# A graph-network kernel on one core: attention weighing, the z gate's bank and the gates' low halves put in other places of the step

**Profile.** One profiled execution on the slowest core, in us unless ns is written; L12 is line 12 of the kernel. 1 busy time (PEld: TensorE's weight loads), 2 busy tenths in 40 slices (PEclk: granted clock), 3 DMA queues, 4 the chain that ended last, 5 costly groups with the idle time before them and its releaser, 6 DMA issues. The chain is left out here.

```text
span 622.7 us, 14938 instructions
## 1 busy us (share of the span) xinstructions
PE 566.6 (91%) x4922; PEld 505.7 (81%) x4922; DVE 459.2 (74%) x968; ACT 478.1 (77%) x1550; POOL 469.1 (75%) x338
## 2 busy tenths in 40 slices
PE   3564899999999999999999999999999999999995
PEld 2453888889898888888898888888898888888884
DVE  3683588787887878787887878787887878776444
ACT  2374696969787896969797897969697887959541
POOL 6948186978979696978979696978879696963150
PEclk9869699999999999999999999999999999999998
DMA  6919181826446281926345281917355371900000
GB/s 202 228 59 192 61 179 35 204 63 172 91 132 121 93 177 34 207 63 173 81 143 111 102 168 34 213 58 179 75 151 102 113 140 35 220 20 12 8 20 17
DMA packets 51532, 69.85 MB, mean 112 GB/s; under 512 B 4537, under 2 KB 38992, under 8 KB 47280
## 3 DMA queue, kind: packets, MB, share of 16 engines
q1 hardware_dynamic: 51504, 69.50, 46.1%
HBM read 48.32 MB, written 20.97 MB: 111 GB/s over the span
## 5 line engine op out<-in xcount | busy, mean ns | idle before, releaser
L539 ACT ACTIVATE prob<-prob,minus_max 128x128 f32<-128x128 f32 x512 | 198.2, 397 | 10.9 <-DVE minus_max L779 10.9
L418 POOL TENSOR_TENSOR prob<-prob,neg 128x1024 f32<-128x1024 f32 x64 | 157.9, 2467 | 5.0
L414 POOL TENSOR_TENSOR prob<-adj_t,we 128x1024 f32<-128x1024 f32 x64 | 124.0, 1938 | 14.1 <-PE ps_t L1096 9.4
L539 ACT ACTIVATION_READ_ACCUMULATOR prob<-prob,minus_max 128x1 f32 x512 | 100.2, 196 | 0.0
L779 DVE TENSOR_REDUCE minus_max<-prob 128x8 f32<-128x1024 f32 x64 | 77.7, 1215 | 1.2
L1096 PE MATMUL ps_t<-ident,prob 128*128 128x128 f32 x512 | 69.0, 278 | 2.0 <-ACT probT L550 2.0
L550 ACT ACTIVATE probT<-ps_t 128x512 f32<-128x512 f32 x128 | 69.0, 595 | 0.0
L737 DVE TENSOR_TENSOR prob<-ps_s,prob 128x1024 f32<-128x1024 f32 x48 | 57.8, 1203 | 14.1 <-PE ps_s L1007 14.0
L1096 PEld LDWEIGHTS ps_t<-ident,prob 128*128 128x128 f32 x512 | 57.6, 142 | 8.9 <-issue 3.4
L477 POOL TENSOR_TENSOR late<-ghn,late 128x512 f32<-128x512 f32 x15 | 24.3, 1619 | 39.2 <-issue 36.6
L1108 PE MATMUL ps_s<-probT,v_pad 128*32 128x128 f32 x1024 | 39.2, 278 | 14.9 <-ACT probT L550 14.9
(11 more groups left out here) (217 smaller groups left out, 1731.3 us busy)
## 6 DMA issues: line engine op xcount, KB each, us to landing
Q<-qk_dram SPq DMA_DIRECT2D x64, 256.0 KB, 4.4
qk_dram<-q_split SPq DMA_DIRECT2D x16, 512.0 KB, 2.8
qk_dram<-k_split SPq DMA_DIRECT2D x16, 512.0 KB, 3.5
K<-qk_dram SPq DMA_DIRECT2D x32, 256.0 KB, 7.5
K<-qk_dram SPq DMA_DIRECT2D x64, 128.0 KB, 8.0
xt<-in_x_dram SPq DMA_DIRECT2D x16, 256.0 KB, 4.1
adj_t<-in_adj_dram SPq DMA_DIRECT2D x16, 256.0 KB, 2.7
xr<-in_x_dram SPq DMA_DIRECT2D x16, 256.0 KB, 2.8
```

Of the source, the lines that this page charges most:

```text
L414: gp.tensor_tensor(prob[:, b], adj_t[:, parity, b].unsqueeze(1).broadcast_to([P, H, P]), we[:, :].unsqueeze(2).broadcast_to([P, H, P]), AL ...
L418: gp.tensor_tensor(prob[:, b], prob[:, b], neg[:, b].unsqueeze(1).broadcast_to([P, H, P]), ALU.add).then_inc(edge_made, 1)
L539: last = nc.scalar.activation(prob[:, b, h], prob[:, b, h], ACT.Exp, bias=minus_max[:, b, h:h + 1], accum_out=sums[:, b, h:h + 1])
```

**Starting point.**

| what | us |
|---|---|
| time, median of 3 runs (lowest to highest) | 627.23 (626.77 to 627.74) |
| the profiled execution, its own time | 624.51 |
| its span | 622.7 |
| busy: TensorE, ScalarE, GpSimd, VectorE | 566.6, 478.1, 469.1, 459.2 |
| one step in the middle (TensorE's first scores of the next group, start at 302.64 and 337.50) | 34.86 |
| wait of TensorE for the copies of the probabilities before weighing, 120 to 560 us: total, times, longest | 10.5, 13, 0.8 |
| wait of ScalarE for `y` before `c_hi`, same stretch: total, times, longest | 42.7, 13, 3.3 |
| one `y` half (VectorE, L881) and one `n_lo` (L862) | 0.48, 0.68 |
| granted TensorE clock in the middle steps, share of full speed | 1.00 |

**Computes.**

```python
h = relu(layernorm(x))
q, k, v = h @ W_q.T, h @ W_k.T, h @ W_v.T            # 8 heads of 16
scores = q @ k.T / 4 + adj * W_e[head]               # masked where adj == 0
x = x + (softmax(scores) @ v) @ W_o.T
h = relu(layernorm(x))
h1 = relu(bn1(conv1(h)))                             # 1 tap
x_conv = relu(h + bn2(conv2(h1)))                    # 17 taps
s = h @ w_se.T + b_se
A = exp(-squared_distance(s)) * adj
x_nmp = A @ relu(h @ w_msg.T + b_msg)
gi = concat(x_conv, x_nmp) @ w_ih.T + b_ih           # 3 x 128
gh = h @ w_hh.T + b_hh
r, z = sigmoid(gi_r + gh_r), sigmoid(gi_z + gh_z)
n = tanh(gi_n + r * gh_n)
x = x + (1 - z) * n + z * h
```

**Patch.**

- On TensorE, `weigh(2)` and `weigh(3)` stand behind the fifth pair tap and ahead of the next group's first scores; they stood behind the sixth tap and those scores. The product for `ghn` moves from between `pair_taps(0, 3)` and `flip(3)` to ahead of the transposes of `oT`, which stand before `weigh(0)`. In the gates the products with the high half of `n` come first, then those with the high half of `c`, then the low halves of `n` and of `c`.
- `ps_z` lies in bank 2, with `ps_ghn`; it lay in bank 7. The waits follow.
- On ScalarE, `nn` is taken behind `h1`, `n_hi` behind the copy for `aT`, and the exponential of the next group's first graph is cut in halves around `c_hi`.
- On VectorE, the multiplication for `aT` comes ahead of `add_edge(p, 0)`, `row_max(p, 0)` right behind it, `n_lo` behind the moments of `x2`, and the second z operation behind `h2_lo` of the next step. VectorE adds epsilon to the second layernorm's variance, which GpSimd did.
- On GpSimd, the second layernorm's power comes ahead of the first one's.

The diff, without the declaration of the new semaphore `one_z_made`:

```diff
@@ -182,7 +182,7 @@
         bank = [ps_s[:, i, :] for i in range(4)] + [ps_t[:, 0, :], ps_t[:, 1, :], ps6[:, :], ps7[:, :]]
         ps_av = bank[0]
         ps_scores = ps_t[:, 0:2, :], ps_s[:, 2:4, :], ps_s[:, 0:2, :], ps_s[:, 2:4, :]
-        ps_hT, ps_ghn = bank[0], bank[2]
+        ps_hT, ps_ghn, ps_z = bank[0], bank[2], bank[2]
         ps_outT, ps_spread, ps_wo = (bank[3],) * 3
         ps_qk = bank[1], bank[0]
         ps_adjT, ps_s3, ps_v = bank[4], bank[4], bank[5]
@@ -190,7 +190,7 @@
         ps_h2T, ps_msg = bank[6], bank[6]
         ps_even, ps_pairs = (bank[6][:, 0:G * HALF].rearrange("p (b m) -> p b m", b=G),) * 2
         ps_odd = bank[7][:, 0:G * (HALF + 2)].rearrange("p (b m) -> p b m", b=G)
-        ps_conv1, ps_dist, ps_nmp, ps_z = (bank[7],) * 4
+        ps_conv1, ps_dist, ps_nmp = (bank[7],) * 3
 
 
         ld_vec, ld_qk, ld_we, ld_w1, ld_w2, ld_c2 = (
...
@@ -456,7 +456,7 @@
                     for b in range(G):
                         count(gp, probT_full, t * (2 * G) + (2 * b + 2) if has(t) else 0)
                         edge(t + 1, b, 1 - q)
-                        if b == (1 if isinstance(t, int) and t == -1 else 2) and has(t + 2):
+                        if b == 1 and isinstance(t, int) and t == -1:
                             rstd(mv1, ve1, rstd1, moments1, var1_made, rstd1_made, t + 2)
                         if b == 2 and isinstance(t, int) and t == -1:
 
@@ -466,10 +466,11 @@
                             gp.wait_ge(iv_sum, 1)
                             gp.tensor_tensor(iv[:, :], iv[:, :], minus_half[:, 0:2], ALU.pow
                                              ).then_inc(iv_ready, 1)
-                elif has(t + 2):
+                if has(t):
+                    groups(gp, var2_made, t)
+                    gp.tensor_tensor(rstd2[:, :], ve2[:, :], minus_half[:, :], ALU.pow).then_inc(rstd2_made, 1)
+                if has(t + 2) and not (isinstance(t, int) and t == -1):
                     rstd(mv1, ve1, rstd1, moments1, var1_made, rstd1_made, t + 2)
-                if has(t):
-                    rstd(mv2, ve2, rstd2, moments2, var2_made, rstd2_made, t)
                 if has(l) and not closing(t):
                     groups(gp, ghn_made, l)
                     groups(gp, r_made, l)
@@ -531,14 +532,16 @@
                         nc.scalar.activation(qk_split[n][:, 0], qk_bank(n, g), ACT.Copy
                                              ).then_inc(qk_hi_made[n], 1)
 
-                def exp(g, b):
+                def exp(g, b, heads=range(H)):
                     if not has(g):
                         return
-                    count(act, max_negated, g * G + b + 1)
-                    for h in range(H):
+                    if heads[0] == 0:
+                        count(act, max_negated, g * G + b + 1)
+                    for h in heads:
                         last = nc.scalar.activation(prob[:, b, h], prob[:, b, h], ACT.Exp,
                                                     bias=minus_max[:, b, h:h + 1], accum_out=sums[:, b, h:h + 1])
-                    last.then_inc(exp_made, 1)
+                    if heads[-1] == H - 1:
+                        last.then_inc(exp_made, 1)
 
                 def copy_probT(b):
 
@@ -568,10 +571,6 @@
                     hidden(p)
                 if isinstance(t, int) and t == 1:
                     exp(t, 0)
-                if has(l - 1):
-                    groups(act, cand_made, l - 1)
-                    nc.scalar.activation(nn[:, :], cand[:, :], ACT.Tanh, bias=vec[:, V_IH + 2:V_IH + 3]
-                                         ).then_inc(nn_made, 1)
                 if has(l):
 
                     groups(act, conv1_full, l)
@@ -583,6 +582,10 @@
                     nc.scalar.activation(h1_hi[:, :, :, EDGE:EDGE + HALF], planes,
                                          ACT.Relu, bias=shift12[:, 0:1], scale=scale12[:, 0:1]
                                          ).then_inc(h1_made, 1)
+                if has(l - 1):
+                    groups(act, cand_made, l - 1)
+                    nc.scalar.activation(nn[:, :], cand[:, :], ACT.Tanh, bias=vec[:, V_IH + 2:V_IH + 3]
+                                         ).then_inc(nn_made, 1)
                 if not opening:
                     high_qk(0, p)
                     high_qk(1, p)
@@ -621,10 +624,6 @@
                 copy_probT(1)
                 exp(t, 3)
                 copy_probT(2)
-                if has(l):
-                    groups(act, nmp_full, l)
-                    groups(act, gin_full, l - 1)
-                    nc.scalar.activation(n_hi[:, :], ps_nmp, ACT.Copy).then_inc(n_hi_made, 1)
                 if has(t):
                     groups(act, rden_made, t, G)
                     groups(act, spread_full, t - 1)
@@ -637,19 +636,26 @@
                     groups(act, wo_full, t - 1)
                     nc.scalar.activation(aT[:, :], ps_spread, ACT.Copy).then_inc(spread_made, 1)
                 if has(l):
+                    groups(act, nmp_full, l)
+                    groups(act, gin_full, l - 1)
+                    nc.scalar.activation(n_hi[:, :], ps_nmp, ACT.Copy).then_inc(n_hi_made, 1)
+                if has(l):
                     groups(act, ghn_full, l)
                     groups(act, rg_made, l - 1)
                     nc.scalar.activation(ghn[:, :], ps_ghn, ACT.Identity,
                                          bias=vec[:, V_HH + 2:V_HH + 3]).then_inc(ghn_made, 1)
-                    groups(act, y_made, l)
-                    groups(act, gin_full, l - 1)
-                    nc.scalar.activation(c_hi[:, :], y[:, :], ACT.Relu).then_inc(c_hi_made, 1)
                 if isinstance(t, int) and t == -1:
                     setup(2, 4)
                     values(0)
                     setup(4, SU)
                 if not opening:
-                    exp(p, 0)
+                    exp(p, 0, range(0, H // 2))
+                if has(l):
+                    groups(act, y_made, l)
+                    groups(act, gin_full, l - 1)
+                    nc.scalar.activation(c_hi[:, :], y[:, :], ACT.Relu).then_inc(c_hi_made, 1)
+                if not opening:
+                    exp(p, 0, range(H // 2, H))
                 if has(l):
 
                     groups(act, oT_made, l - 1)
@@ -791,6 +797,8 @@
                     V_.scalar_tensor_tensor(h2_lo[:, :], ps_h2T, 0.0, h2_hi[:, :].bitcast(F32), ALU.max, ALU.subtract
                                             ).then_inc(h2_lo_made, 1)
                 if has(l - 1):
+                    groups(dve, one_z_made, l - 1)
+                    V_.tensor_scalar(rz[:, 1], rz[:, 1], 0.5, 0.5, ALU.mult, ALU.add).then_inc(z_made, 1)
                     groups(dve, rg_made, l - 1)
                     groups(dve, gin_full, l - 1)
                     groups(dve, nn_made, l - 2)
@@ -856,11 +864,6 @@
                     V_.tensor_tensor(out_t[:, q].rearrange("p b n -> p (b n)"), ps_outT,
                                      x2[:, q].rearrange("p b n -> p (b n)"), ALU.add).then_inc(out_made, 1)
                 even_columns()
-                if has(l):
-                    groups(dve, n_hi_made, l)
-                    groups(dve, gin_full, l - 1)
-                    V_.tensor_tensor(n_lo[:, :], ps_nmp, n_hi[:, :].bitcast(F32), ALU.subtract
-                                     ).then_inc(n_lo_made, 1)
                 if has(t + 2):
                     moments_1(t + 2, q)
                 if isinstance(t, int) and t == -1:
@@ -868,20 +871,19 @@
                     V_.tensor_tensor(c2_n[:, :, 2:TAPS:2], c2_n[:, :, 1:TAPS - 1:2], c2_n[:, :, 2:TAPS:2],
                                      ALU.add).then_inc(pairs_summed, 1)
                     setup(FIRST_PAIRS, SU)
-                if not opening:
-                    add_edge(p, 0)
                 if has(t):
                     groups(dve, av_full, t, G)
                     groups(dve, spread_made, t)
                     V_.tensor_tensor(aT[:, :], ps_av, aT[:, :], ALU.mult).then_inc(aT_made, 1)
+                if not opening:
+                    add_edge(p, 0)
+                    row_max(p, 0)
                 if has(l):
 
                     groups(dve, conv2_full, l)
                     groups(dve, odd_res_made, l)
                     V_.scalar_tensor_tensor(y_halves[:, :, :, 1], ps_pairs, scale12[:, 1:2], odd_res[:, :, :],
                                             ALU.mult, ALU.add).then_inc(y_made, 1)
-                if not opening:
-                    row_max(p, 0)
                 if has(t):
                     groups(dve, wo_full, t)
                     dve.wait_ge(xr_in, t * 16 + 16)
@@ -890,6 +892,13 @@
                 if has(t):
                     groups(dve, x2_made, t)
                     moments(x2[:, q], st2, mv2, stats2, moments2, t, 1)
+                    groups(dve, moments2, t)
+                    V_.tensor_tensor(ve2[:, :], mv2[:, :, 1], eps_t[:, :], ALU.add).then_inc(var2_made, 1)
```

(48 more changed lines are left out.)

**Effect.** The kernel now needs 1.1% less time.

The changed kernel takes 619.31 us (median of 12 runs, 617.65 to 624.3) against 627.02 us for the kernel before, run beside it. The ratio is 0.9888 with a 95% interval of 0.9866 to 0.9910, or 7.0 us less (5.6 to 8.4).

The account below looks back on a forecast made before the run. TensorE sets the pace, waiting 0.82 us a step at weigh(1) for ScalarE, the slower engine from the r gate on. 11.5 us regained less 1.2 in the closing step: about 10.3 off 627.2, so 617 us, range 613.5 to 623.

Parts of the forecast that it names:

- ghn fills the wait at weigh(1): TensorE, middle step: the ghn product, three matmuls or 0.70 us, put before weigh(1) fills most of its 0.82 us wait.
- hit slack: Moved weighing, z's bank, GpSimd's order, VectorE's epsilon: on engines with slack, bringing TensorE little by themselves.
- nn behind h1 takes 0.38 us out of ScalarE's chain: ScalarE, r gate to the probability copies: moving nn removes its 0.38 us idle; with ghn 1.08 us against 0.82.
- They just suffice: flip(3) comes about 0.8 us earlier, at 334.2; with 0.38 us off, ScalarE's copies from 333.68 are just in time.
- The size: Middle steps: nearly all of 0.82 us gained in each of some 14 steps, 11.5 us.
- The closing step: n_lo behind the last y costs TensorE about 0.48 + 0.68 = 1.2 us once.
- c_hi behind half an exponential: ScalarE, some 1.6 us before c_hi; TensorE may wait 1.1 us a step at the gates, about 631 us; slower 0.06.

**Why the prediction was right, and where it was too high.**

The forecast was 617 us (613.5 to 623) from 627.2; measured were 619.31 us. That lies in the range. The direction was right, and so was the wait that the gain was to come from. The gain of each step was put at nearly all of 0.82 us and was 0.37 us. And the move that the forecast built on brings nothing without another one that it left out.

The main cause of the gain: TensorE and ScalarE form a loop. From TensorE's last gate products on, ScalarE works with hardly a pause (tanh, `h2`, `h1`, the exponentials of two graphs, copies) until the transposed probabilities are copied, and TensorE, which arrived first, waited 0.82 us for them in each step of 34.87 us. Moving the `ghn` product (0.70 us) from behind that wait to ahead of it fills it with work. That pays only if ScalarE also makes `rden_wide`, which TensorE needs next, ahead of `n_hi`. These two moves alone, in the kernel before, brought it from 627.49 to 617.84 us. With the product put back alone, the changed kernel took 627.11 us, which is all of the gain lost.

Point by point:

- **ghn fills the wait at weigh(1).** Right, but not enough by itself. The forecast named this move and nn's as those that count. It took the moved weighing, z's bank, GpSimd's order and VectorE's epsilon to hit slack, and `n_hi` does not appear in it. With the product moved alone, the kernel before took 627.39 us, no gain: the wait went on to the last transposes and to those of `rden_wide`, 0.34 us there, because ScalarE made `n_hi` (0.48 us) first. With `n_hi` behind `rden_wide` as well, and nothing else, it took 617.84 us. The change has `n_hi` even further back, so that it contains this pair. That a forecast without `n_hi` came near the time was luck in this part.
- **nn behind h1 takes 0.38 us out of ScalarE's chain.** This step failed. The wait at nn went, but ScalarE then stood 0.18 us ahead of h1, for conv1's matmul, and 0.26 us ahead of the second exponential, for a row maximum. ScalarE's stretch from the r gate's tanh to that exponential grew from 9.38 to 9.53 us. With nn put back alone the kernel took 617.19 us and its middle steps fell from 34.49 to 34.23 us on average. Even with nn behind h1 and the late row maximum cured (the next point) the step was 34.17 us, so that little of the 0.38 us can come from moving nn: 0.06 us between these two kernels, which differ in the mask's place as well.
- **The row maximum was late because of a collision that the forecast did not look for.** With h1 earlier, GpSimd's `h1_lo` started at 315.01, just ahead of VectorE's mask at 315.15, and the mask took 1.33 us. Before, the mask ran at 317.64 in 0.41 us, and `h1_lo` came behind it at 318.25. With the mask moved behind the row maximum the step fell to 34.17 us. The Trainium skill, "SBUF — State Buffer", section "Who interferes with whom", says that a VectorE instruction in a mode with two ports, which a tensor_scalar can enter, contends with GpSimd: the one that starts first holds the shared pair of ports for its whole length, and the other is blocked. The traces agree, in that the slow mask ended 0.28 us behind GpSimd's instruction both in the changed kernel (316.48 behind 316.20) and in the one with the mask moved (319.64 behind 319.36).
- **"They just suffice", about the copies that flip(3) needs**, once nn's 0.38 us are gone from ScalarE's chain. Too hopeful, since they did not go. `flip(3)` took 1.00 us to the next row in place of 0.87.
- **The size.** The forecast took nearly all of 0.82 us in some 14 steps, 11.5 us. The loop gave 0.37 us in each of 12 middle steps, 4.5 us, and the two steps that follow gave 1.9 us. A step of the changed kernel is ScalarE's stretch from the start of the last gate products to weigh(1), 19.69 us (308.82 to 328.51), and TensorE's from there to the next gate products, 14.84 us (293.98 to 308.82). Before they were 19.53 us (311.24 to 330.77) and 34.87 - 19.53 = 15.34 us. So TensorE's part lost 0.50 of the 0.70 us that were moved, and ScalarE's grew by 0.16.
- **The closing step.** Right: 1.2 us were put down for `n_lo` behind the last y, and TensorE waited 1.18 us there for it. The stretch from the last message product to the end grew by 2.04 us in all, 1.55 of it ahead of the last four transposes and 0.49 from their start on. Most of the 0.49 is the clock: these transposes took 1.11 us for 0.66, with a granted clock of 0.50 (1.2 GHz), and 1.00 (2.4 GHz) in the kernel before. TensorE had stood idle for 4.29 us before them, 4.17 in the kernel before. This part is no cost of the change, as it comes and goes from execution to execution: with the ghn product put back they took 0.66 us after the same 4.29 us, and the kernel before with that product moved alone took 1.11 us after 4.18.
- **c_hi behind half an exponential**, the way in which the change could have been slower: no wait showed up at the gates. `c_hi` was made at 305.71 to 306.33 and used at 306.72.

TensorE's rows of the changed kernel that the point on the closing step speaks of, the wait for `n_lo` and the last transposes (the idle time stands in brackets):

```profile
604.13 0.50 PE L1124 MATMUL ps_s<-n_hi,w_hi 128*128 128x512 f32 x1 [1.18 <-DVE n_lo L900]
...
613.56 1.11 PE L983 MATMUL ps_s<-ident,oT 128*128 128x128 f32 x4 [4.29 <-DVE oT L814]
```

Two things stay open. The median fell by 7.7 us (7.0 by the ratio) where the two profiled executions differ by 4.5. The profiled one of the kernel before was 2.5 us below its median and that of the changed kernel 0.7 above its own, which makes up the sum, but what made these executions differ from their medians no trace shows. And of the 1.9 us of the last two steps the traces give only a part to the one and to the other: the two moves alone shortened them from 67.45 to 66.84 us, and the whole change without the ghn product's move to 66.56 us. Which of the other moves does it was not tried.

**What to carry to other kernels.**

Where the busiest engine waits for another that is itself nearly full, count the whole loop, and ask at every later meeting point on the way round whether the second engine will be in time. A wait that is filled comes back at the next of them: here one move was worth nothing, that move and a second one 9.65 us (617.84 against 627.49 us). The Trainium skill, "Perfetto Trace Analysis", section "Optimization Strategies", tells to keep the matmul engine fed by improving the engines that block it; this case agrees, since it took an order change on ScalarE to make TensorE's pay.

An instruction moved on one engine shifts the start of others, and two of them on VectorE and GpSimd may then meet. After such a move, compare the durations of the small instructions on both, not only the waits.

**What the runs showed of the hardware.**

A VectorE TENSOR_SCALAR of 128x512 f32 took 0.42 us alone and 1.31 to 1.48 us when it started 0.04 to 0.17 us after a GpSimd TENSOR_TENSOR of 1.2 to 1.3 us. It did so in every middle step of three kernels, so that such a meeting is no chance event but a part of the schedule. GpSimd's next instruction, which overlapped the end of the mask, took 0.92 us in the changed kernel and 0.74 in the kernel before.

The granted clock of TensorE between 20 and 40 us, where it was busy for 10.9 to 12.4 of the 20 us, was 0.53 to 0.73 of full speed in eight profiles and differed from execution to execution of nearly the same program, also between two profiles of the kernel before (0.64 and 0.73). In the middle steps it was 1.00 in both kernels.
